# Attention and table-decoded feed-forward on 8 cores: transfers reordered in the prologue, at the turn to Q and in the down stage

## The chip, the cores and the metric

The kernel runs on the 8 cores of one Trainium2 chip. The metric is the device time in microseconds of the slowest core, the median of several runs.

## What is computed

```python
xn = layernorm(x)                        # x: (2, 4096, 2048) f32
Q = relu(xn @ Wq.T + bq) * decay         # 16 heads of 128, decay over the position
K = relu(xn @ Wk.T + bk) * decay
V = xn @ Wv.T + bv
KV, Ksum = K^T V, sum of K over positions        # per head
att = (Q @ KV) / (Q @ Ksum + 1e-6) @ Wo.T + bo
gate, up = xn @ lut[gate_idx].T, xn @ lut[up_idx].T   # 5504 x 2048 indices in 0..15
ffn = (silu(gate) * up) @ lut[down_idx].T
out = x + att + ffn
```

## The kernel before

Each core owns 1024 positions (8 tiles t of 128) of one batch element. Stage A computes K, V and KV for all 32 tiles of its sequence, 128 units u of 16 + 16 matmuls of 128x512 each; units 0 to 7 are the own tiles with the first quarter of the weights, units 8 to 31 the own tiles with the other three. Then come Q, the gate and up projections with the attention output between them, and the down stage, which gathers Wo and the down projection in PSUM in four column quarters q. In all stages ScalarE and VectorE decode the 129 index tiles `gi` into bf16 weights `wdec`: ScalarE writes "planes" (`pln`), VectorE takes their minimum (`L397`), and the tile goes out to `wh` and comes back as `wring` or `w3r`. How many planes are done by which unit or quarter is fixed by the tables `PL_A`, `PL_Q`, `PL_G`, `PL_D`. The sync queue and GpSimd's queue issue the transfers in program order, each with its waits.

Of the kernel before, what the change touches and what calls it, by code (L numbers as in the profile page):

```python
# [23 lines left out]
OT = 8  # L24
DC = 16
IC = 43
NG = 2 * IC
# [51 lines left out]
def planes_by_unit():  # L79
    out, n = [], PL_PRO  # L80
    for u in range(NU):
        if u >= 4:
            n += 2 if u < 6 else (4 if u % 5 == 0 else 3)
        out.append(n)
    return out


PL_PRO = 6
# [7 lines left out]
PL_D = [PL_G[-1] + 36 + 44 * q for q in range(4)]  # L96
# [9 lines left out]
PRE_K = [tile_at(PL_G[-1]) + d for d in (2, 9, 16, 23)]  # L106
GRP = [(0, 3), (3, 3), (6, 3), (9, 3), (12, 2), (14, 2)]


def build():  # L110
# [20 lines left out]
    with es:  # L131
# [189 lines left out]
        def dec_idx(eng, k):  # L321
            if k >= 2:
                eng.wait_ge(s_pl, PL0[k - 1])
                if vec_pairs(k - 2):
                    eng.wait_ge(s_mn, 7 * (k - 2) + (1, 1, VEC2 + 1)[vec_pairs(k - 2)])
            eng.dma_start(out=gi[k % 2][:], in_=gidx[k, :, :]).then_inc((s_gis if k < KW + 2 else s_gi)[k % 2], 16)  # L326
# [34 lines left out]
        def dec_code(vector, k):  # L361
            w32 = gi[k % 2][:].bitcast(I32)
            if k < KW + 2:
                vector.wait_ge(s_gis[k % 2], 16 * (k // 2 + 1))
            else:
                vector.wait_ge(s_gi[k % 2], 16 * ((k - KW) // 2))
            vector.tensor_scalar(w32, w32, 0x0E010E01, 0x30003000, ALU.bitwise_and,  # L367
                                 ALU.bitwise_or).then_inc(s_e, 1)
# [132 lines left out]
        def v_mm(tensor, u, nxt=None):  # L501
            t, j = unit(u)
            if t == 0 and j > 0:
                tensor.wait_ge(s_wv[j], 64)
            if u > 0:
                tensor.wait_ge(s_ve, u)
            for dc in range(DC):
                if u == 0 and dc % 4 == 0:
                    tensor.wait_ge(s_wv0[dc // 4], 16)
                if nxt is not None and dc == 8:  # L510
                    own_pe(tensor, nxt)
                i = tensor.matmul(pp[1][:], xT(t, dc), wv_bf[:, j, dc, :],  # L512
                                  start=(dc == 0), stop=(dc == DC - 1))
            i.then_inc(s_v, 1)
# [100 lines left out]
        with nc.Block() as blk:  # L615
            @blk.sync
            def _(sync):
# [4 lines left out]
                sync.dma_start(out=xts[1][:], in_=xb[128:256, :]).then_inc(s_x[1], 16)  # L622
                dec_idx(sync, 0)
                for t in (2, 3):
                    sync.wait_ge(s_wk0[2 * t - 3], 16)
                    sync.dma_start(out=xts[t][:], in_=xb[t * 128 : (t + 1) * 128, :]).then_inc(s_x[t], 16)
                dec_idx(sync, 1)
                sync.dma_start(out=bq_sb[:], in_=bq).then_inc(s_bq, 16)
                sync.dma_start(out=epc_sb[:], in_=epc).then_inc(s_ep, 16)
                for t in range(4, OT + 1):  # L630
                    sync.wait_ge(s_xn, 2 * (t - 3))
                    sync.dma_start(out=xts[x_slot(t)][:],
                                   in_=xb[t * 128 : (t + 1) * 128, :]).then_inc(s_x[x_slot(t)], 16)
                kd = 0
                for u in range(4, NU):
                    p, r = OT + (u - 28) // 4, (u - 28) % 4
                    if u >= 28 and r == 1 and p < NT:
                        xT_dma(sync, p)
                        if p + 1 < NT:
                            sync.dma_start(out=xts[0][:],  # L640
                                           in_=xb[(p + 1) * 128 : (p + 2) * 128, :]).then_inc(s_x[0], 16)
                    if u == 123:
                        sync.wait_ge(s_xn, 2 * NT)
                        sync.dma_start(out=bv_sb[:], in_=bv).then_inc(s_bv, 16)
                    while PL0[kd + 1] <= PL_A[u]:
                        if kd < KW:
                            dec_idx(sync, kd + 2)
                        dec_out(sync, kd)
                        kd += 1
                while kd < KS:  # L650
                    dec_out(sync, kd)
                    kd += 1
# [40 lines left out]
            def _(gpsimd):  # L693
# [11 lines left out]
                gpsimd.wait_ge(s_x[2], 16)  # L705
# [3 lines left out]
                for j in range(1, 4):  # L709
                    if j == 1:  # L710
                        gpsimd.wait_ge(s_x[1], 32)
                    elif j == 3:
                        gpsimd.wait_ge(s_xn, 2 * OT)
# [11 lines left out]
                for u in range(8, NU):  # L725
# [6 lines left out]
                    while kd < KS and PL0[kd + 1] <= PL_A[u]:  # L732
                        dec_idx(gpsimd, kd + 2)
                        kd += 1
                while kd < KS:
                    dec_idx(gpsimd, kd + 2)
                    kd += 1
                for k in range(KS, NK):
# [3 lines left out]
                    if k == tile_at(PL_G[36]):  # L742
                        for i in range(2):
                            gpsimd.wait_ge(s_oT, 2 * OT)
                            gpsimd.dma_start(out=wos[i][:], in_=wo[0, :, i * 4096 : (i + 1) * 4096]).then_inc(s_wos[i], 16)
                    for q in range(4):
                        if k == PRE_K[q]:
                            if q < 3:
                                for i in range(2):
                                    s = 2 * (q + 1) + i  # L750
                                    if s == 2:
                                        gpsimd.wait_ge(s_u, NG)
                                    else:
                                        gpsimd.wait_ge(s_ch, wo_free(s - 3))
                                    gpsimd.dma_start(out=wos[s % 3][:],
                                                     in_=wo[q + 1, :, i * 4096 : (i + 1) * 4096]).then_inc(s_wos[s % 3], 16)
# [7 lines left out]
            def _(scalar):  # L764
# [3 lines left out]
                for t in range(4):  # L768
                    ln_root(scalar, t)
                    ln_norm_act(scalar, t)  # L770
                    if t >= 2:
                        scalar.wait_ge(s_sc8, 1)
                        dec_act(scalar, t)
                    own_evict_a(scalar, t)
                    own_evict_b(scalar, t)
                ln_root(scalar, 4)
                ln_norm_act(scalar, 4)
                dec_act(scalar, 4)
                v_evict(scalar, 0)
                own_evict_a(scalar, 4)  # L780
                dec_act(scalar, 5)
                v_evict(scalar, 1)
                ln_root(scalar, 5)
                ln_norm_act(scalar, 5)
                v_evict(scalar, 2)
                dec_act(scalar, 6)
                own_evict_a(scalar, 5)
                v_evict(scalar, 3)
                ln_root(scalar, 6)
                ln_norm_act(scalar, 6)  # L790
                for u in range(4, NU):
                    if u > 28 and u % 4 == 1 and u < NU - 4:
# [6 lines left out]
                    if u == 4:  # L799
                        ln_root(scalar, 7)  # L800
                        ln_norm_act(scalar, 7)
# [13 lines left out]
            def _(vector):  # L815
# [30 lines left out]
                ln_stats(vector, 0)  # L846
                ln_scale(vector, 0)
                ln_stats(vector, 1)
                ln_scale(vector, 1)
                dec_code(vector, 0)  # L850
                ln_stats(vector, 2)
                ln_scale(vector, 2)
# [3 lines left out]
                ln_stats(vector, 3)  # L856
                ln_scale(vector, 3)
                dec_dve(vector, 3)
                k_evict(vector, 1)
                ln_stats(vector, 4)  # L860
                ln_scale(vector, 4)
                dec_dve(vector, 4)
                own_evict_b(vector, 4)
                ln_stats(vector, 5)
                dec_dve(vector, 5)
                ln_scale(vector, 5)
                k_evict(vector, 2)
                vector.drain()
                k_evict(vector, 3)
                ln_stats(vector, 6)  # L870
                own_evict_b(vector, 5)
                ln_scale(vector, 6)
                dec_dve(vector, 6)
                for u in range(4, NU):
                    if u == 8:
                        vector.wait_ge(s_bk, 16)
                    p, r = OT + (u - 28) // 4, (u - 28) % 4
                    k_evict(vector, u)
                    if u in (4, 5):
                        dec_dve(vector, PL_A[u] - 1)  # L880
                        if u == 4:
                            ln_stats(vector, 7)
                        own_evict_b(vector, u + 2)
                        if u == 4:
                            ln_scale(vector, 7)
# [52 lines left out]
            def _(tensor):  # L938
# [9 lines left out]
                v_mm(tensor, 0, 4)  # L948
# [4 lines left out]
                v_mm(tensor, 3, 5)  # L953
                kv_mm(tensor, 2)
                for u in range(4, NU):
                    k_mm(tensor, u)
                    v_mm(tensor, u, u + 2 if u < 6 else None)
# [43 lines left out]
                for q in range(4):  # L1001
                    def mm(t, c):
                        if c < WCH:
                            s = 2 * q + c // 8
                            if c % 8 == 0:
                                tensor.wait_ge(s_wos[s % 3], 16 * (s // 3 + 1))
# [98 lines left out]
```

## Times and profile before

| | before |
|---|---|
| time, median of 3 runs | 2175.44 us (2175.15 to 2189.67) |
| profiled execution | 2173.9 us, span 2172.4 us |
| TensorE matmul busy | 2079.5 us (96%) |
| VectorE busy | 1826.6 us (84%) |
| ScalarE busy | 1931.6 us (89%) |
| GpSimd busy | 168.5 us (8%) |
| DMA share, 30 to 40, 60 to 80, 80 to 100 us | 0.98, 1.05, 1.03 |
| DMA share, 990 to 1000, 1010 to 1020 us | 1.04, 1.04 |
| granted clock, 1000 to 1010 us | 0.58 |
| TensorE busy, 1000 to 1100 us | 88.39 us |
| plane minimum, VectorE L397, mean of one | 1225 ns |
| index code, VectorE L367, mean of one | 686 ns |
| pair on VectorE, L372 and L375, mean of one | 754 and 813 ns |
| plane on ScalarE, L355, mean of one | 2087 ns |

Times are microseconds from the start of the span unless marked ns. "Busy" doesn't count issues of DMAs and waits. The DMA share is the mean busy share of the 16 DMA engines. The granted clock is a share of TensorE's full speed. A wait is put down to what came last.

### The profile page before, as it was taken

How to read it: one execution, taken by the hardware profiler on the slowest of the kernel's cores; microseconds unless marked ns; L12 is line 12 of the kernel's file. 1: busy time of each engine (PE TensorE's matmuls, PEld its weight loads, DVE VectorE, ACT ScalarE, POOL GpSimd, SP SyncE). 2: the span in 40 equal slices, each digit the busy share in tenths (PEclk: the TensorE clock that was granted, in tenths of full speed). 3: DMA queues.
4: the chain of work that ended last, by engine and by line, in shares of the span. 5: the costliest groups of instructions: out<-in, count | busy, mean ns of one | idle time of the engine just before them, and what ended most of it. 6: DMA issues, size and time to landing. Idle time of an engine off the chain costs nothing.

```text
span 2172.4 us, 31029 instructions; the slowest of 8 cores (2160.6 to 2172.4 us)
## 1 busy us (share of the span) xinstructions
PE 2079.5 (96%) x10177; PEld 961.1 (44%) x10177; DVE 1826.6 (84%) x2171; ACT 1931.6 (89%) x1168; POOL 168.5 (8%) x294
## 2 busy tenths in 40 slices
PE   5899999999999999996999999999999999999996
PEld 2444444444444444443444444444444444444442
DVE  4677889888888899884998898989988988798995
ACT  4799999999999999995999999999999997878894
POOL 1200000000000000010000000000001011111110
PEclk9999999999999999998999999999999999999998
DMA  9991144453344434359134444434346387868663
GB/s 224 203 176 68 62 114 127 122 120 95 115 113 126 126 96 136 98 135 177 68 109 144 146 146 136 146 130 152 136 146 182 119 223 206 226 176 236 192 167 116
DMA packets 133313, 311.42 MB, mean 143 GB/s; under 512 B 59682, under 2 KB 59810, under 8 KB 127906
## 3 DMA queue, kind: packets, MB, share of 16 engines
q0 software_dynamic: 40032, 141.05, 25.7%
q1 hardware_dynamic: 93122, 168.38, 25.3%
q8 instruction: 84, 1.38, 0.3%
q14 instruction: 75, 0.61, 0.1%
HBM read 254.87 MB, written 76.02 MB: 152 GB/s over the span
## 4 chain that ended last, share of the span: by engine, by line
PE 53%; DVEq 19%; DVE 10%; DMA 8%; ACT 5%; issue 5%; POOL 0%; ACTq 0%; POOLq 0%; SPq 0%
PE kvb L990 20%; PE pp L512 13%; DVEq L396 13%; PE pp L497 6%; PE ps_o L497 6%; DMA gi<-gidx 5%; DVE wdec L397 5%; ACT pln L355 4%; PE pp L990 4%; DVEq L371 2%; DVEq L521 2%; DVE wdec L372 2%; DMA wv_bf<-wv 1%; DVE st L409 1%; DVEq L410 1%
## 5 line engine op out<-in xcount | busy, mean ns | idle before, releaser
L355 ACT ACTIVATE pln<-gi,bi,sc 128x2048 uint16<-128x2048 bf16 x870 | 1765.9, 2087 | 148.6 <-DVE wdec L397 147.4
L397 DVE TENSOR_TENSOR wdec<-wdec,pln 128x2048 uint16<-128x2048 uint16 x903 | 1106.0, 1225 | 127.6 <-ACT pln L355 47.6
L990 PE MATMUL kvb<-xown,wring 128*128 128x512 bf16 x2304 | 508.3, 379 | 0.0
L512 PE MATMUL pp<-wv_bf,xmid 128*128 128x512 bf16 x1536 | 348.8, 380 | 15.8 <-ACT vbuf L531 15.6
L990 PEld LDWEIGHTS kvb<-xown,wring 128*128 128x128 bf16 x2304 | 223.2, 98 | 259.5 <-issue 0.4
L512 PEld LDWEIGHTS pp<-wv_bf,xmid 128*128 128x128 bf16 x1536 | 149.3, 98 | 202.9 <-issue 27.8
L1015 PE MATMUL kvb<-w3r,hT 128*128 128x512 bf16 x860 | 213.4, 383 | 21.9 <-DMA w3r<-wh 21.9
L326 POOL DMA_DIRECT2D gi<-gidx x119 | 68.5, 576 | 1612.6 <-ACT pln L355 1065.2
L497 PE MATMUL pp<-wk_bf,xmid 128*128 128x512 bf16 x768 | 173.5, 379 | 0.0
L497 PE MATMUL ps_o<-wk_bf,xmid 128*128 128x512 bf16 x768 | 173.5, 379 | 0.0
L1015 PEld LDWEIGHTS kvb<-w3r,hT 128*128 128x128 bf16 x860 | 84.7, 99 | 126.4 <-issue 27.2
L367 DVE TENSOR_SCALAR gi<-gi 128x1024 int32<-128x1024 int32 x129 | 88.5, 686 | 53.1 <-DMA gi<-gidx 52.8
L512 PE MATMUL pp<-wv_bf,xown 128*128 128x512 bf16 x512 | 119.4, 386 | 5.6 <-DMA wv_bf<-wv 3.6
L497 PEld LDWEIGHTS pp<-wk_bf,xmid 128*128 128x128 bf16 x768 | 73.2, 98 | 79.3
L497 PEld LDWEIGHTS ps_o<-wk_bf,xmid 128*128 128x128 bf16 x768 | 72.2, 97 | 79.4
L990 PE MATMUL pp<-xown,wring 128*128 128x512 bf16 x448 | 101.2, 379 | 0.0
L1015 PE MATMUL pp<-w3r,hT 128*128 128x512 bf16 x344 | 100.5, 388 | 0.0
L375 DVE TENSOR_SCALAR wdec<-wdec,hi,lo 128x2048 uint16<-128x2048 uint16 x108 | 87.9, 813 | 8.5
L372 DVE TENSOR_SCALAR wdec<-gi,swi 128x1024 int32<-128x1024 int32 x108 | 81.4, 754 | 11.5 <-issue 1.6
L409 DVE BATCH_NORM_STATS2 st<-xt 128x6 f32<-128x512 f32 x128 | 78.9, 679 | 13.8 <-DMA xt<-xb 13.6
L531 ACT CAST vbuf<-pp 128x512 bf16<-128x512 f32 x128 | 73.3, 573 | 18.3 <-PE pp L512 18.1
L971 PE MATMUL pp<-xown,wq_bf 128*128 128x512 bf16 x336 | 76.0, 384 | 7.1 <-DVE QT L898 7.1
(115 smaller groups left out, 1483.9 us busy)
## 6 DMA issues: line engine op xcount, KB each, us to landing
gi<-gidx POOLq DMA_DIRECT2D x119, 512.0 KB, 4.3
wring<-wh SPq DMA_DIRECT2D x86, 512.0 KB, 3.5
wh<-wdec POOLq DMA_DIRECT2D x69, 512.0 KB, 3.2
xt<-xb SPq DMA_DIRECT2D x32, 1024.0 KB, 8.1
wh<-wdec SPq DMA_DIRECT2D x60, 512.0 KB, 3.4
w3r<-wh SPq DMA_DIRECT2D x43, 512.0 KB, 6.7
wk_bf<-wk POOLq DMA_DIRECT2D x16, 512.0 KB, 28.5
wv_bf<-wv POOLq DMA_DIRECT2D x16, 512.0 KB, 39.7
```

What stands on the lines that cost most here:

```text
L355: scalar.activation(out[:], gi[k % 2][:].bitcast(BF16), AF.Abs, bias=bi8[:, p : p + 1], scale=sc8[:, p : p + 1]).then_inc(s_pl, 1)
L367: vector.tensor_scalar(w32, w32, 0x0E010E01, 0x30003000, ALU.bitwise_and, ALU.bitwise_or).then_inc(s_e, 1)
L372: vector.tensor_scalar(w[:].bitcast(I32), gi[k % 2][:].bitcast(I32), swi[:, i : i + 1], None, ALU.bitwise_xor)
L375: vector.tensor_scalar(w[:], w[:], hi[:, i : i + 1], lo[:, i : i + 1], ALU.mult, ALU.max)
L396: vector.drain()
L397: vector.tensor_tensor(wdec[k % 2][:], wdec[k % 2][:], pln[(7 * k + m) % NS][:], ALU.min).then_inc(s_mn, 1)
L409: vector.bn_stats(st6[:, c, :], x_t[:, c * 512 : (c + 1) * 512])
L497: i = tensor.matmul(kb[:], xT(t, dc), wk_bf[:, j, dc, :], start=(dc == 0), stop=(dc == DC - 1))
L512: i = tensor.matmul(pp[1][:], xT(t, dc), wv_bf[:, j, dc, :], start=(dc == 0), stop=(dc == DC - 1))
L971: i = tensor.matmul(qbank[g % 3][:], wq_bf[:, j, dc, c0 : c0 + 128], xown[:, dc, h2 * 512 : (h2 + 1) * 512], start=(dc == 0), stop=(dc == ...
L990: i = tensor.matmul(bank[g % 6][:], wring[k % 3][:, dc * 128 : (dc + 1) * 128], xown[:, dc, h2 * 512 : (h2 + 1) * 512], start=(dc == 0), s ...
L1015: return tensor.matmul(dbank[t][:], hT[:, ic, t * 128 : (t + 1) * 128], w3r[n3 % NW3][:, r * 512 : (r + 1) * 512], start=False, stop=(ic = ...
```

## The change

In the prologue the x tiles 2 and 3 are issued at once, index tile 0 after the second quarter of Wv's first slice, tile 1 after x tile 5; GpSimd's waits on x before Wv and before the next Wk slice go. Six planes fewer are decoded by unit 6; ScalarE and VectorE put the normalization of x before decoding. From seven units before the end of stage A to the end of Q (`KA` to `KS`), the sync queue issues the index tiles, which GpSimd's queue did. The halves of Wo (1 MB in SBUF each) are cut in two, and the four pieces issued with four successive tiles. `PL_D`, the planes done before each quarter's eviction, is 40, 85, 130, 175 behind `PL_G[-1]` instead of 36, 80, 124, 168.

```diff
@@ -80,12 +80,12 @@
     out, n = [], PL_PRO
     for u in range(NU):
         if u >= 4:
-            n += 2 if u < 6 else (4 if u % 5 == 0 else 3)
+            n += 1 if u < 7 else (4 if u % 5 == 0 else 3)
         out.append(n)
     return out
 
 
-PL_PRO = 6
+PL_PRO = 4
 KW = 8
 PL_A = planes_by_unit()
 PL_Q = [PL_A[-1] + 13 * (g + 1) // 8 for g in range(2 * H)]
@@ -93,7 +93,7 @@
 while PL0[KS + 2] <= PL_Q[-1]:
     KS += 2
 PL_G = [PL_Q[-1] + 6 * (ic + 1) + (ic + 1) // 8 for ic in range(IC)]
-PL_D = [PL_G[-1] + 36 + 44 * q for q in range(4)]
+PL_D = [PL_G[-1] + 40 + 45 * q for q in range(4)]
 NCH = WCH + IC
 NEV = NCH - 8 - (WCH - 1) + 1
 
@@ -104,6 +104,19 @@
 
 
 PRE_K = [tile_at(PL_G[-1]) + d for d in (2, 9, 16, 23)]
+KA = tile_at(PL_A[NU - 7]) + 2
+
+
+def gi_sync(k):
+
+    return k < KW + 2 or KA <= k < KS + 2
+
+
+def gi_count(k):
+
+    return sum(1 for i in range(k % 2, k + 1, 2) if gi_sync(i) == gi_sync(k))
+
+
 GRP = [(0, 3), (3, 3), (6, 3), (9, 3), (12, 2), (14, 2)]
 
 
@@ -323,7 +336,7 @@
                 eng.wait_ge(s_pl, PL0[k - 1])
                 if vec_pairs(k - 2):
                     eng.wait_ge(s_mn, 7 * (k - 2) + (1, 1, VEC2 + 1)[vec_pairs(k - 2)])
-            eng.dma_start(out=gi[k % 2][:], in_=gidx[k, :, :]).then_inc((s_gis if k < KW + 2 else s_gi)[k % 2], 16)
+            eng.dma_start(out=gi[k % 2][:], in_=gidx[k, :, :]).then_inc((s_gis if gi_sync(k) else s_gi)[k % 2], 16)
 
         def dec_out(eng, k):
             eng.wait_ge(s_mn, 7 * (k + 1))
@@ -360,10 +373,7 @@
 
         def dec_code(vector, k):
             w32 = gi[k % 2][:].bitcast(I32)
-            if k < KW + 2:
-                vector.wait_ge(s_gis[k % 2], 16 * (k // 2 + 1))
-            else:
-                vector.wait_ge(s_gi[k % 2], 16 * ((k - KW) // 2))
+            vector.wait_ge((s_gis if gi_sync(k) else s_gi)[k % 2], 16 * gi_count(k))
             vector.tensor_scalar(w32, w32, 0x0E010E01, 0x30003000, ALU.bitwise_and,
                                  ALU.bitwise_or).then_inc(s_e, 1)
 
@@ -507,7 +517,7 @@
             for dc in range(DC):
                 if u == 0 and dc % 4 == 0:
                     tensor.wait_ge(s_wv0[dc // 4], 16)
-                if nxt is not None and dc == 8:
+                if nxt is not None and dc == 4:
                     own_pe(tensor, nxt)
                 i = tensor.matmul(pp[1][:], xT(t, dc), wv_bf[:, j, dc, :],
                                   start=(dc == 0), stop=(dc == DC - 1))
@@ -620,20 +630,25 @@
                 sync.dma_start(out=eye_sb[:], in_=eye_in).then_inc(s_eye, 16)
                 sync.dma_start(out=dk_sb[:], in_=dkc).then_inc(s_dk, 16)
                 sync.dma_start(out=xts[1][:], in_=xb[128:256, :]).then_inc(s_x[1], 16)
+                for t in (2, 3):
+                    sync.dma_start(out=xts[t][:], in_=xb[t * 128 : (t + 1) * 128, :]).then_inc(s_x[t], 16)
+                sync.wait_ge(s_wv0[1], 16)
                 dec_idx(sync, 0)
-                for t in (2, 3):
-                    sync.wait_ge(s_wk0[2 * t - 3], 16)
-                    sync.dma_start(out=xts[t][:], in_=xb[t * 128 : (t + 1) * 128, :]).then_inc(s_x[t], 16)
-                dec_idx(sync, 1)
-                sync.dma_start(out=bq_sb[:], in_=bq).then_inc(s_bq, 16)
-                sync.dma_start(out=epc_sb[:], in_=epc).then_inc(s_ep, 16)
-                for t in range(4, OT + 1):
+                for t in range(4, OT):
                     sync.wait_ge(s_xn, 2 * (t - 3))
-                    sync.dma_start(out=xts[x_slot(t)][:],
-                                   in_=xb[t * 128 : (t + 1) * 128, :]).then_inc(s_x[x_slot(t)], 16)
+                    sync.dma_start(out=xts[t % 4][:],
+                                   in_=xb[t * 128 : (t + 1) * 128, :]).then_inc(s_x[t % 4], 16)
+                    if t == 5:
+                        dec_idx(sync, 1)
                 kd = 0
                 for u in range(4, NU):
                     p, r = OT + (u - 28) // 4, (u - 28) % 4
+                    if u == 12:
+                        sync.dma_start(out=bq_sb[:], in_=bq).then_inc(s_bq, 16)
+                        sync.dma_start(out=epc_sb[:], in_=epc).then_inc(s_ep, 16)
+                        sync.wait_ge(s_xn, 10)
+                        sync.dma_start(out=xts[0][:],
+                                       in_=xb[OT * 128 : (OT + 1) * 128, :]).then_inc(s_x[0], 16)
                     if u >= 28 and r == 1 and p < NT:
                         xT_dma(sync, p)
                         if p + 1 < NT:
@@ -643,11 +658,12 @@
                         sync.wait_ge(s_xn, 2 * NT)
                         sync.dma_start(out=bv_sb[:], in_=bv).then_inc(s_bv, 16)
                     while PL0[kd + 1] <= PL_A[u]:
-                        if kd < KW:
+                        if gi_sync(kd + 2):
                             dec_idx(sync, kd + 2)
                         dec_out(sync, kd)
                         kd += 1
                 while kd < KS:
+                    dec_idx(sync, kd + 2)
                     dec_out(sync, kd)
                     kd += 1
                 for k in range(NG):
@@ -702,14 +718,11 @@
                     gpsimd.dma_start(out=wk_bf[:, 0, 4 * c : 4 * c + 4, :],
                                      in_=wk[0, :, c * 2048 : (c + 1) * 2048]).then_inc(s_wk0[c], 16)
                 gpsimd.dma_start(out=bk_bf[:, 0:512], in_=bk[:, 0:512]).then_inc(s_bk0, 16)
-                gpsimd.wait_ge(s_x[2], 16)
                 for c in range(4):
                     gpsimd.dma_start(out=wv_bf[:, 0, 4 * c : 4 * c + 4, :],
                                      in_=wv[0, :, c * 2048 : (c + 1) * 2048]).then_inc(s_wv0[c], 16)
                 for j in range(1, 4):
-                    if j == 1:
-                        gpsimd.wait_ge(s_x[1], 32)
-                    elif j == 3:
+                    if j == 3:
                         gpsimd.wait_ge(s_xn, 2 * OT)
                     for c in range(4):
                         gpsimd.dma_start(out=wk_bf[:, j, 4 * c : 4 * c + 4, :],
@@ -730,30 +743,28 @@
                             gpsimd.dma_start(out=wq_bf[:, j, 4 * c : 4 * c + 4, :],
                                              in_=wq[j, :, c * 2048 : (c + 1) * 2048]).then_inc(s_wq[j], 16)
                     while kd < KS and PL0[kd + 1] <= PL_A[u]:
-                        dec_idx(gpsimd, kd + 2)
+                        if not gi_sync(kd + 2):
+                            dec_idx(gpsimd, kd + 2)
                         kd += 1
-                while kd < KS:
-                    dec_idx(gpsimd, kd + 2)
-                    kd += 1
                 for k in range(KS, NK):
                     if k + 2 < NK:
                         dec_idx(gpsimd, k + 2)
                     dec_out(gpsimd, k)
-                    if k == tile_at(PL_G[36]):
-                        for i in range(2):
-                            gpsimd.wait_ge(s_oT, 2 * OT)
-                            gpsimd.dma_start(out=wos[i][:], in_=wo[0, :, i * 4096 : (i + 1) * 4096]).then_inc(s_wos[i], 16)
+                    c = k - tile_at(PL_G[36])
+                    if 0 <= c < 4:
+                        gpsimd.wait_ge(s_oT, 2 * OT)
+                        gpsimd.dma_start(out=wos[c // 2][:, c % 2 * 4 : c % 2 * 4 + 4, :],
+                                         in_=wo[0, :, c * 2048 : (c + 1) * 2048]).then_inc(s_wos[c // 2], 16)
                     for q in range(4):
-                        if k == PRE_K[q]:
-                            if q < 3:
-                                for i in range(2):
-                                    s = 2 * (q + 1) + i
-                                    if s == 2:
-                                        gpsimd.wait_ge(s_u, NG)
-                                    else:
-                                        gpsimd.wait_ge(s_ch, wo_free(s - 3))
-                                    gpsimd.dma_start(out=wos[s % 3][:],
-                                                     in_=wo[q + 1, :, i * 4096 : (i + 1) * 4096]).then_inc(s_wos[s % 3], 16)
+                        c = k - PRE_K[q]
+                        if q < 3 and 0 <= c < 4:
+                            s = 2 * (q + 1) + c // 2
+                            if s == 2:
+                                gpsimd.wait_ge(s_u, NG)
+                            else:
+                                gpsimd.wait_ge(s_ch, wo_free(s - 3))
+                            gpsimd.dma_start(out=wos[s % 3][:, c % 2 * 4 : c % 2 * 4 + 4, :],
+                                             in_=wo[q + 1, :, c * 2048 : (c + 1) * 2048]).then_inc(s_wos[s % 3], 16)
                         if PRE_K[q] <= k < PRE_K[q] + 4:
                             for t in (2 * (k - PRE_K[q]), 2 * (k - PRE_K[q]) + 1):
                                 gpsimd.wait_ge(s_xo[t], 16 * (q + 1))
@@ -765,30 +776,35 @@
                 scalar.wait_ge(s_lut, 16)
                 scalar.copy(lut_b[:], lut_s[:]).then_inc(s_lb, 1)
                 scalar.wait_ge(s_cst, 1)
-                for t in range(4):
+                for t in range(2):
                     ln_root(scalar, t)
                     ln_norm_act(scalar, t)
-                    if t >= 2:
-                        scalar.wait_ge(s_sc8, 1)
-                        dec_act(scalar, t)
                     own_evict_a(scalar, t)
                     own_evict_b(scalar, t)
+                for t in (2, 3):
+                    ln_root(scalar, t)
+                    ln_norm_act(scalar, t)
+                for t in (2, 3):
+                    own_evict_a(scalar, t)
+                    own_evict_b(scalar, t)
+                scalar.wait_ge(s_sc8, 1)
+                dec_act(scalar, 2)
+                v_evict(scalar, 0)
+                dec_act(scalar, 3)
                 ln_root(scalar, 4)
+                v_evict(scalar, 1)
                 ln_norm_act(scalar, 4)
-                dec_act(scalar, 4)
-                v_evict(scalar, 0)
+                v_evict(scalar, 2)
+                ln_root(scalar, 5)
                 own_evict_a(scalar, 4)
-                dec_act(scalar, 5)
-                v_evict(scalar, 1)
-                ln_root(scalar, 5)
                 ln_norm_act(scalar, 5)
-                v_evict(scalar, 2)
-                dec_act(scalar, 6)
+                v_evict(scalar, 3)
+                dec_act(scalar, PL_PRO)
                 own_evict_a(scalar, 5)
-                v_evict(scalar, 3)
-                ln_root(scalar, 6)
-                ln_norm_act(scalar, 6)
                 for u in range(4, NU):
+                    if u in (4, 5):
+                        ln_root(scalar, u + 2)
+                        ln_norm_act(scalar, u + 2)
                     if u > 28 and u % 4 == 1 and u < NU - 4:
                         dec_act(scalar, PL_A[u - 1] + 1)
                         ln_root(scalar, OT + (u - 28) // 4)
@@ -796,9 +812,6 @@
                     v_evict(scalar, u)
                     if u in (4, 5):
                         own_evict_a(scalar, u + 2)
-                    if u == 4:
-                        ln_root(scalar, 7)
-                        ln_norm_act(scalar, 7)
                 dec_act(scalar, PL_Q[-1])
                 for ic in range(IC):
                     for h2 in range(2):
@@ -843,46 +856,35 @@
                     vector.tensor_scalar(swi[:, i : i + 1], swt[:, i : i + 1],
                                          0x30003000 + i * 0x02000200, None, ALU.bitwise_or)
                 vector.drain().then_inc(s_sc8, 1)
-                ln_stats(vector, 0)
-                ln_scale(vector, 0)
-                ln_stats(vector, 1)
-                ln_scale(vector, 1)
-                dec_code(vector, 0)
-                ln_stats(vector, 2)
-                ln_scale(vector, 2)
+                for t in range(4):
+                    ln_stats(vector, t)
+                    ln_scale(vector, t)
                 vector.wait_ge(s_bk0, 16)
                 vector.wait_ge(s_dk, 16)
                 k_evict(vector, 0)
-                ln_stats(vector, 3)
-                ln_scale(vector, 3)
-                dec_dve(vector, 3)
+                vector.drain()
                 k_evict(vector, 1)
+                dec_code(vector, 0)
+                dec_dve(vector, 2)
                 ln_stats(vector, 4)
                 ln_scale(vector, 4)
-                dec_dve(vector, 4)
+                k_evict(vector, 2)
+                ln_stats(vector, 5)
+                ln_scale(vector, 5)
+                k_evict(vector, 3)
                 own_evict_b(vector, 4)
-                ln_stats(vector, 5)
-                dec_dve(vector, 5)
-                ln_scale(vector, 5)
-                k_evict(vector, 2)
-                vector.drain()
-                k_evict(vector, 3)
-                ln_stats(vector, 6)
+                dec_dve(vector, PL_PRO)
                 own_evict_b(vector, 5)
-                ln_scale(vector, 6)
-                dec_dve(vector, 6)
                 for u in range(4, NU):
                     if u == 8:
                         vector.wait_ge(s_bk, 16)
                     p, r = OT + (u - 28) // 4, (u - 28) % 4
+                    if u in (4, 5):
+                        ln_stats(vector, u + 2)
+                        ln_scale(vector, u + 2)
                     k_evict(vector, u)
                     if u in (4, 5):
-                        dec_dve(vector, PL_A[u] - 1)
-                        if u == 4:
-                            ln_stats(vector, 7)
                         own_evict_b(vector, u + 2)
-                        if u == 4:
-                            ln_scale(vector, 7)
                     else:
                         dec_dve(vector, PL_A[u - 1] + 1)
                         if u >= 28 and p < NT:
@@ -945,16 +947,16 @@
                 for t in range(3):
                     k_mm(tensor, t, t + 1)
                 k_mm(tensor, 3)
-                v_mm(tensor, 0, 4)
+                v_mm(tensor, 0)
                 v_mm(tensor, 1)
                 kv_mm(tensor, 0)
                 v_mm(tensor, 2)
                 kv_mm(tensor, 1)
-                v_mm(tensor, 3, 5)
+                v_mm(tensor, 3, 4)
                 kv_mm(tensor, 2)
                 for u in range(4, NU):
-                    k_mm(tensor, u)
-                    v_mm(tensor, u, u + 2 if u < 6 else None)
+                    k_mm(tensor, u, u + 1 if u < 7 else None)
+                    v_mm(tensor, u)
                     kv_mm(tensor, u - 1)
                 tensor.wait_ge(s_ke, NU - 1)
                 for h in range(H):
@@ -1003,7 +1005,7 @@
                         if c < WCH:
                             s = 2 * q + c // 8
                             if c % 8 == 0:
-                                tensor.wait_ge(s_wos[s % 3], 16 * (s // 3 + 1))
+                                tensor.wait_ge(s_wos[s % 3], 32 * (s // 3 + 1))
                             return tensor.matmul(dbank[t][:], OTs[:, c, t * 128 : (t + 1) * 128],
                                                  wos[s % 3][:, c % 8, :], start=(c == 0), stop=False,
                                                  skip_group_check=True)
```

## Rows read from the trace of the kernel before

**Rows 1.** Timeline of TensorE, 0 to 160 us: start, duration, instruction, idle time and its releaser.

```profile
16.35 1.87 PE L497 MATMUL pp<-wk_bf,xown 128*128 128x512 bf16 x4 [1.39 <-ACT xown L442]
...
62.37 1.42 PE L512 MATMUL pp<-wv_bf,xown 128*128 128x512 bf16 x4 [3.56 <-DMA wv_bf<-wv]
...
80.62 3.61 PE L497 MATMUL kvb<-wk_bf,xown 128*128 128x512 bf16 x16
```

**Rows 2.** Waits of TensorE, 900 to 1110 us: total, times, longest.

```profile
PE kvb L544 <- ACT vbuf L531: 10.9, 1, 10.9
PE pp L971 <- DVE QT L898: 7.1, 4, 5.5
```

**Rows 3.** Waits of all engines, 1750 us to the end.

```profile
PE kvb L1015 <- DMA w3r<-wh: 21.9, 4, 9.8
DVE gi L367 <- DMA gi<-gidx: 21.5, 4, 8.2
```

## The prediction

> TensorE is busy 96% of the span, so only its idle stretches can be won, and three of them lie where the change acts.
>
> Prologue. V of unit 0 waits for Wv until 62.37 us, and unit 4 starts at 80.62 [rows 1]. DMA is saturated there (share 0.98 to 1.05 from 30 to 100 us, in the table), so order is what counts: two index tiles move behind, and x2, x3 and Wv no longer wait for one another. I take V of unit 0 about 10 us earlier. The first matmul (16.35 us) doesn't move. With fewer planes among the early units the lead should hold through unit 8: -10 us.
>
> Turn to Q. The index tile stands behind Wq; VectorE and ScalarE stall, and TensorE behind them for 10.9 and 7.1 us [rows 2]. The granted clock falls to 0.58 of full speed for 10 us, another 3 or so. Index tiles by the sync queue come beside Wq: -18 us.
>
> Down stage. TensorE waits 21.9 us for decoded tiles, so decoding sets the end; VectorE loses 21.5 us to late index tiles, whose issue stands behind Wo [rows 3]. Wo in smaller pieces should save some 17 of these. But six planes, a tile's worth, are moved from the early units into this stage. By the table a tile costs VectorE 7 x 1.225 + 0.686 + 2 x (0.754 + 0.813), or 12.4 us, and about 13.3 with its drains. Net -4 us, not the whole -21.9. The new PL_D follows both shifts and costs nothing.
>
> Sum: -32, less 2 us for index tiles still late beside Wq: 2175 - 30 = 2145 us.
>
> The strongest way to no gain: index tiles remain late in the down stage (+13 net there) and x4 to x7 run late beside the second weight slices, so the prologue gives nothing, while the turn to Q gains only half; this ends at about 2179 us.
>
> I expect 2145 us, 8 times in 10 between 2131 and 2163; faster by over 1% 0.68, within 1% 0.28, slower by over 1% 0.04.

## The result and the profile after

The kernel took 2143.85 us (2143.66 to 2144.64, 4 runs) against 2176.19 us before (2175.15 to 2189.67, 4 runs); the ratio is 0.9841, 95% interval 0.9807 to 0.9874. The profiled execution took 2143.66 us, span 2142.0 us on core 0 (before: core 1).

Where the time went is seen best by stages. The table is worked out from the traces: the start of the first matmul of each stage (of its weight load for Q, gate/up and down), and of the last plane minimum (the `TENSOR_TENSOR` on `wdec`), on each core; each entry is the median over the eight cores, in us (medians don't add up exactly). On the chips of the experiments below, pairs of cores were often some 20 us late, in the kernel before as well (in the one traced case at a granted clock of 0.81 from 38 to 198 us), so those runs are read by these stages, with the times of executions without such a pair beside them.

| stretch | before | after | difference |
|---|---|---|---|
| start to unit 4 | 79.8 | 68.0 | -11.8 |
| unit 4 to unit 8 | 30.9 | 34.0 | +3.1 |
| unit 8 to the first Q matmul | 876.6 | 877.4 | +0.8 |
| Q stage | 132.5 | 112.5 | -20.0 |
| gate/up stage | 608.6 | 608.4 | -0.2 |
| down stage to the last plane minimum | 413.5 | 408.2 | -5.3 |
| from there to the end | 27.5 | 26.8 | -0.7 |
| span, median core | 2169.6 | 2136.6 | -33.0 |

The timeline of TensorE after, core 0, 0 to 160 us (start, duration, instruction, idle time before it and its releaser), answers to [rows 1]:

```profile
16.82 1.87 PE L507 MATMUL pp<-wk_bf,xown 128*128 128x512 bf16 x4 [1.39 <-ACT xown L452]
...
44.90 3.61 PE L507 MATMUL pp<-wk_bf,xown 128*128 128x512 bf16 x16
48.34 3.62 PE L522 MATMUL pp<-wv_bf,xown 128*128 128x512 bf16 x16
...
70.54 0.40 PE L554 MATMUL kvb<-vbuf,kbuf 128*128 128x129 bf16 x4
```

V of unit 0 now runs in one piece at 48.34 us; before, its last four matmuls started at 62.37 (on core 1). The group at 70.54 is the last before unit 4. K of unit 0 starts no earlier.

The waits of TensorE after, 900 to 1110 us, answer to [rows 2]: neither the 10.9 us before the last unit's KV nor the 7.1 us in Q is left. The second line is a new, small wait for the first gate tile.

```profile
PE pp L522 <- ACT vbuf L541: 2.5, 3, 1.3
PE kvb L992 <- DMA wring<-wh: 1.5, 1, 1.5
```

The stretch view of the same core (busy time and count of PE, PEld, DVE, ACT and POOL, granted clock, DMA share, GB/s) has the clock at 1.00 where it was 0.58, with the DMA engines as full as before. Before, core 1, and after, core 0:

```profile
1000.00:1010.00 10.00, 5.76 (x22) 2.55 (x23) 7.67 (x14) 10.00 (x7) 0.00 (x0) 0.58 1.01 161
1000.00:1010.00 10.00, 9.95 (x47) 4.55 (x47) 7.61 (x10) 10.00 (x7) 0.00 (x0) 1.00 1.03 228
```

The waits after, 1750 us to the end, answer to [rows 3]. VectorE hardly waits for index tiles, but TensorE still waits 20.0 us for the last down tiles. Of VectorE's 13.6 us for TensorE, all but 0.6 come after the last plane minimum.

```profile
PE kvb L1017 <- DMA w3r<-wh: 20.0, 4, 9.1
DVE xo L935 <- PE kvb L1017: 13.6, 6, 8.9
...
DVE gi L377 <- DMA gi<-gidx: 1.0, 1, 1.0
```

For the experiments on the down stage below, VectorE's waits on core 0 up to the last plane minimum are needed. Before, 1690 to 2145 us, it had none for TensorE:

```profile
DVE gi L367 <- DMA gi<-gidx: 23.5, 3, 10.2
DVE wdec L397 <- ACT pln L355: 10.5, 19, 0.9
```

After, 1690 to 2120 us:

```profile
DVE wdec L407 <- ACT pln L368: 12.5, 22, 0.8
DVE xo L935 <- PE pp L1017: 1.6, 2, 1.0
DVE xo L935 <- PE ps_o L1017: 1.1, 2, 0.8
DVE gi L377 <- DMA gi<-gidx: 1.0, 1, 1.0
...
DVE xo L935 <- PE kvb L1017: 0.6, 1, 0.6
```

### The profile page after: what moved, and what is told of

It is laid out like the page before. It is cut to its first block, busy times and chain, and to the rows that moved or that the text cites. A ratio compares the mean times of both kernels' runs of the same rounds, so it can differ in the third digit from the quotient of the medians.

```text
span 2142.0 us, 30840 instructions; the slowest of 8 cores (2132.5 to 2142.0 us)
## 1 busy us (share of the span) xinstructions
PE 2055.2 (96%) x9976; PEld 958.1 (45%) x10177; DVE 1828.8 (85%) x2171; ACT 1931.3 (90%) x1168; POOL 168.1 (8%) x292
## 4 chain that ended last, share of the span: by engine, by line
PE 69%; DVEq 12%; DVE 7%; ACT 4%; issue 4%; DMA 3%; SPq 0%; POOL 0%; ACTq 0%; POOLq 0%
PE kvb L992 23%; PE pp L522 13%; DVEq L406 7%; PE kvb L1017 7%; PE ps_o L507 6%; PE pp L507 6%; PE pp L992 4%; ACT pln L368 4%; PE pp L1017 3%; DVE wdec L407 3%; PE kvb L1009 2%; DVEq L531 2%; DMA wv_bf<-wv 2%; PE ps_o L1017 1%; DVEq L381 1%
## 5 line engine op out<-in xcount | busy, mean ns | idle before, releaser
L339 POOL DMA_DIRECT2D gi<-gidx x109 | 64.2, 589 | 1569.9 <-ACT pln L368 1026.9
L377 DVE TENSOR_SCALAR gi<-gi 128x1024 int32<-128x1024 int32 x129 | 88.7, 688 | 12.7 <-DMA gi<-gidx 12.2
L522 PEld LDWEIGHTS pp<-wv_bf,xown 128*128 128x128 bf16 x512 | 50.1, 99 | 66.8 <-issue 8.8
```

What stands on the lines that cost most here:

```text
L522: i = tensor.matmul(pp[1][:], xT(t, dc), wv_bf[:, j, dc, :], start=(dc == 0), stop=(dc == DC - 1))
```

## What held the index tile at the turn to Q

GpSimd's timeline of the kernel before, core 0, shows the order in its queue:

```profile
963.37 2.12 POOL L730 DMA_DIRECT2D wq_bf<-wq  x4 [8.60 <-PE pp L497]
970.53 2.75 POOL L730 DMA_DIRECT2D wq_bf<-wq  x4 [5.04 <-PE ps_o L497]
973.27 0.54 POOL L326 DMA_DIRECT2D gi<-gidx  x1
977.96 1.05 POOL L730 DMA_DIRECT2D wq_bf<-wq  x2 [4.16 <-PE pp L497]
979.32 1.05 POOL L730 DMA_DIRECT2D wq_bf<-wq  x2 [0.30 <-issue]
985.11 2.12 POOL L730 DMA_DIRECT2D wq_bf<-wq  x4 [4.73 <-PE ps_o L497]
987.18 0.57 POOL L326 DMA_DIRECT2D gi<-gidx  x1
```

VectorE on the same core and in the same kernel:

```profile
994.45 0.69 DVE L367 TENSOR_SCALAR gi<-gi 128x1024 int32<-128x1024 int32 x1 [13.49 <-DMA gi<-gidx]
1022.50 0.69 DVE L367 TENSOR_SCALAR gi<-gi 128x1024 int32<-128x1024 int32 x1 [11.75 <-DMA gi<-gidx]
```

The tile issued at 973.27 is used 21 us later, the one issued at 987.18 35 us later, after the whole of Wq. By the landing times in the trace the queue works them off in order: the first tile, issued behind eight of the sixteen transfers of Wq, lands at 994.4 us, between the eighth (992.5) and the ninth (997.5); the second lands at 1022.4, behind the sixteenth (1021.2). ScalarE then has no tile to decode, and since it also evicts V, and VectorE evicts Q, both in program order, TensorE stops with them. Its waits on the same core, 900 to 1110 us:

```profile
PE kvb L544 <- ACT vbuf L531: 8.3, 1, 8.3
PE pp L971 <- DVE QT L898: 7.0, 4, 5.4
```

## The experiments

Six kernels, each with one part of the change undone, doubled or alone. Stages are medians over the cores of the profiled execution, worked out as above.

**The turn to Q undone.** GpSimd issues the index tiles again, behind Wq.

```diff
-    return k < KW + 2 or KA <= k < KS + 2
+    return k < KW + 2
```

> Index tiles around the turn to Q issued again by GpSimd's queue behind Wq; all else as after the change. Theory A (the position of the index tiles behind Wq in that queue makes the stall): from the first Q matmul to the first gate/up matmul 113 us become about 132 again, VectorE waits some 25 us for index tiles between 960 and 1110 us, and the kernel takes 2144 + 19 = 2163 us. Theory B (the stall goes because the decoding plan is six planes later and the tile boundaries moved off Wq's transfers): that stretch stays at 113 to 117 us and the kernel at about 2145 us.

The time was 2156.5 and 2157.9 us (median of all ten runs 2179.8). The Q stage took 125.6 us, 13.1 more than after the change: Theory A's direction, two thirds of its size. TensorE waits once for a Q eviction, 9.1 us on core 0. Waits of VectorE, core 0, 960 to 1110 us:

```profile
DVE gi L377 <- DMA gi<-gidx: 16.6, 3, 14.2
```

One long wait (14.2 us) and two short ones, where the kernel before has two long ones (13.49 and 11.75). GpSimd's timeline of this run shows index tiles issued at 956.1, 971.3 and 986.9 us: the first is ahead of three of Wq's four slices, and the third, behind them all, is needed late enough to cost 0.56 us. So how many tiles are caught depends on where their boundaries fall among Wq's slices.

**The turn to Q alone.** The kernel before, with only `gi_sync`, `gi_count` and the index tiles from `KA` to `KS` on the sync queue.

```diff
+KA = tile_at(PL_A[NU - 7]) + 2
+def gi_sync(k):
+    return k < KW + 2 or KA <= k < KS + 2
...
-            eng.dma_start(out=gi[k % 2][:], in_=gidx[k, :, :]).then_inc((s_gis if k < KW + 2 else s_gi)[k % 2], 16)
+            eng.dma_start(out=gi[k % 2][:], in_=gidx[k, :, :]).then_inc((s_gis if gi_sync(k) else s_gi)[k % 2], 16)
```

> The kernel before with one part of the change: the sync queue issues the index tiles from seven units before the end of stage A to the end of Q, beside Wq in GpSimd's queue. Theory A (order behind Wq is the whole loss at the turn): the Q stage takes 113 us instead of 132, all later stages as before, the kernel 2156 us. Theory B (a third of the gain, 6 us, came from the decoding plan being six planes later, as undoing the queue alone gave back only 13 us): the Q stage takes 117 to 120 us, the kernel 2160 to 2164 us.

The time was 2155.0 us against 2175.9 for the kernel before, run beside it, ratio 0.9881 (0.9779 to 0.9984). The Q stage took 110.6 us, 21.9 less than before; all other stretches stayed within 1.0 us of before. Theory A holds and Theory B falls: the later decoding plan is not needed for this gain. On core 0, VectorE has no wait for an index tile between 960 and 1110 us, and its clock and DMA row reads

```profile
1000.00:1010.00 10.00, 10.00 (x49) 4.51 (x47) 9.54 (x13) 8.93 (x5) 0.00 (x0) 1.00 1.02 223
```

The DMA engines are as busy as before. Of the index tiles issued between 960 and 1030 us on core 0, five land here 3.3 to 10.7 us after their issue (median 9.8); in the kernel before, three took 10.4 to 35.2 us (median 21.1). Order, not bandwidth, was lacking.

**The order of the prologue's transfers undone**, with the new order of compute and the fewer planes kept.

```diff
-                for t in (2, 3):
-                    sync.dma_start(out=xts[t][:], in_=xb[t * 128 : (t + 1) * 128, :]).then_inc(s_x[t], 16)
-                sync.wait_ge(s_wv0[1], 16)
                 dec_idx(sync, 0)
+                for t in (2, 3):
+                    sync.wait_ge(s_wk0[2 * t - 3], 16)
+                    sync.dma_start(out=xts[t][:], in_=xb[t * 128 : (t + 1) * 128, :]).then_inc(s_x[t], 16)
+                dec_idx(sync, 1)
...
+                gpsimd.wait_ge(s_x[2], 16)
...
+                    if j == 1:
+                        gpsimd.wait_ge(s_x[1], 32)
```

> The order of the prologue's transfers as before (index tiles 0 and 1 early, x2 and x3 behind Wk's quarters, Wv behind x2, the second Wk slice behind x5), with the new order of compute and the fewer planes kept. Theory A (order of transfers): unit 4 starts near 80 us instead of 68, unit 8 near 111 instead of 102, the kernel 2144 + 8 = 2152 us. Theory B (fewer planes and the layer norm ahead of decoding make the gain): unit 8 stays within 2 us of 102, the kernel at about 2145 us.

The time was 2155.9 us (2152.6 to 2157.6, 4 runs). Unit 4 started at 80.2 and unit 8 at 114.2 us, 12.2 later than after the change; the stages behind stayed within 0.6 us of after. TensorE, core 1:

```profile
55.39 1.86 PE L522 MATMUL pp<-wv_bf,xown 128*128 128x512 bf16 x4 [3.73 <-DMA wv_bf<-wv]
61.88 1.87 PE L522 MATMUL pp<-wv_bf,xown 128*128 128x512 bf16 x4 [4.62 <-DMA wv_bf<-wv]
```

Theory A holds and was too low: unit 8 comes 3.5 us later than in the kernel before (110.7), so with the old order of transfers the new order of compute costs that much, and the new order of transfers is worth 12 us on top of it. The new order of transfers under the old order of compute was not run. From unit 4 to unit 8 this run takes 34.0 us like the kernel after: the 3.1 us more there come with the order of compute. The traces split them alike on all cores: TensorE's waits for a normalized tile are 1.6 us instead of 0.3, and the other 1.8 are the transposes of one more tile (48 instructions instead of 32).

**Wo in halves again**, each pair with one tile.

```diff
-                    c = k - tile_at(PL_G[36])
-                    if 0 <= c < 4:
-                        gpsimd.wait_ge(s_oT, 2 * OT)
-                        gpsimd.dma_start(out=wos[c // 2][:, c % 2 * 4 : c % 2 * 4 + 4, :],
-                                         in_=wo[0, :, c * 2048 : (c + 1) * 2048]).then_inc(s_wos[c // 2], 16)
+                    if k == tile_at(PL_G[36]):
+                        for i in range(2):
+                            gpsimd.wait_ge(s_oT, 2 * OT)
+                            gpsimd.dma_start(out=wos[i][:], in_=wo[0, :, i * 4096 : (i + 1) * 4096]).then_inc(s_wos[i], 16)
...
```

> Wo again in two transfers of 1 MB with one tile, all else as after. Theory A (the index tile stuck behind Wo costs VectorE time that decides the end): VectorE's waits for index tiles in the down stage rise from 1 to about 20 us, from the first down matmul to the last plane minimum 408 become 420 to 427 us, and the kernel takes 2156 to 2163 us. Theory B (the down stage gained from the new split of planes PL_D, and the waits for index tiles are absorbed where VectorE waits for TensorE anyway): under 4 us, about 2146 us.

The time was 2162.0 to 2166.9 us in five runs (median of all ten 2175.8). The down stage to the last minimum took 429.0 us, 20.8 more than after; the cores lay between 421.8 and 433.9. On core 0, which had 15.7 more, the waits of VectorE from 1690 to 2120 us are

```profile
DVE gi L377 <- DMA gi<-gidx: 21.3, 3, 8.6
DVE wdec L407 <- ACT pln L368: 10.5, 19, 0.8
DVE wdec L407 <- issue: 0.9, 2, 0.5
DVE wdec L382 <- issue: 0.4, 1, 0.4
```

Theory A holds, and on the median core the cost is above its range.

**Six more planes left to the down stage.**

```diff
-            n += 1 if u < 7 else (4 if u % 5 == 0 else 3)
+            n += 1 if u < 7 else (4 if u % 5 == 0 and u > 38 else 3)
```

> Six more planes taken from stage A (units 10, 15, 20, 25, 30 and 35 decode three instead of four) and so left for the down stage. Theory A (VectorE's decoding sets the end, a tile's worth costs about 13 us there): the down stage grows by 11 to 13 us; stage A gives back at most 3; the kernel takes 2152 to 2157 us. Theory B (the waits of VectorE for TensorE in the down stage, 21.5 us in all, absorb it): 2143 to 2147 us.

The time was 2155.2 and 2157.7 us (median of all five runs 2175.2). The down stage took 426.7 us to the last minimum, 18.5 more; stage A from unit 8 gave back 2.4 and the Q stage 1.9. Theory A holds in kind, but the cost is above 13. Theory B counted 21.5 us of VectorE's waits for TensorE; of these 18.2 lie behind the last plane minimum, where there is nothing left to decode. Core 0, VectorE, same stretch:

```profile
DVE xo L935 <- PE kvb L1017: 4.8, 1, 4.8
DVE gi L377 <- DMA gi<-gidx: 2.4, 1, 2.4
DVE xo L935 <- PE pp L1017: 1.3, 2, 1.0
DVE xo L935 <- PE ps_o L1017: 1.1, 2, 0.8
```

VectorE waits 7.2 us for TensorE at evictions; after the change this core has 3.3 (1.6, 1.1 and 0.6) and 1.0 for index tiles. The six planes at 13.3 us (an estimate; the last three index tiles after the change are issued 13.3 and 13.4 us apart), 3.9 us more at evictions and 1.4 more for index tiles make 18.6; the core measured 18.8 (427.0 against 408.2).

**PL_D as before.**

```diff
-PL_D = [PL_G[-1] + 40 + 45 * q for q in range(4)]
+PL_D = [PL_G[-1] + 36 + 44 * q for q in range(4)]
```

> Only PL_D as before (36 + 44 q behind the end of the gate/up stage), all else as after. Theory A (VectorE must not reach an eviction before TensorE has finished the quarter, or it idles while decoding is what sets the end): it gets to the first three evictions 4, 5 and 6 planes earlier, about 2.2 us a plane; its waits for TensorE there rise from about 3 us to 10 to 16, and the down stage to the last plane minimum grows from 408 to 416 to 421 us; the kernel takes 2152 to 2157 us. Theory B (the numbers don't matter, since the last tile's decoding starts as soon as buffers allow): within 2 us of after, 2142 to 2146 us.

The time was 2160.0 us (2159.0 at the least), ratio 0.9905 (0.9864 to 0.9945) against 2175.9 before. The down stage took 423.9 us to the last minimum, 15.7 more, above Theory A's range. Core 0, VectorE, same stretch:

```profile
DVE xo L935 <- PE kvb L1017: 12.2, 3, 5.4
...
DVE xo L935 <- PE pp L1017: 2.8, 3, 1.0
DVE gi L377 <- DMA gi<-gidx: 2.7, 2, 1.8
DVE xo L935 <- PE ps_o L1017: 2.5, 3, 0.8
```

At evictions VectorE waits 17.5 us instead of 3.3, and 2.7 instead of 1.0 for index tiles, but 11.3 instead of 12.5 for ScalarE's planes: 14.7 us more, against 15.2 more measured on this core.

## Why the prediction was right, and where a term was off

The prediction was 2145 us, 30 us less than before; the kernel took 2143.85 us instead of 2176.19, 32.3 less. It was a sum of three stages: -10 for the start of the kernel, -18 for the turn to Q, -4 for the down stage, and 2 us held back. Stage times here are medians over the eight cores of a profiled execution.

**The main cause: the turn to Q.** Of the 33.0 us that the span of the median core lost, 20.0 were lost in the Q stage, from the first Q matmul to the first gate matmul (132.5 to 112.5 us). The index tiles stood behind Wq in GpSimd's queue. On core 0 of the kernel before, VectorE waited 13.49 and 11.75 us for two of them, ScalarE had nothing to decode, and TensorE, whose results the two evict, stopped for 8.3 and 7.0 us (10.9 and 7.1 on core 1). The change has the sync queue issue the tiles. The kernel before with this part alone took 2155.0 us against 2175.9, with a Q stage of 110.6 us and all other stages within 1.0 us of before. The DMA engines were as busy in that stretch with the change (share 1.03, against 1.01 before), yet an index tile issued there landed in a median of 10.1 us on core 0 instead of 21.1 (9.8 with this part alone). The Trainium skill, in "DMA: Bandwidth & Descriptors", section "Queues, rings and completion order", says that each queue has its own ring on each DMA engine, that the engine takes turns between the queues that have work, and, of SyncE's and ScalarE's queues, that a ring is consumed in order. The landings agree, in GpSimd's queue too: the first late tile landed between the eighth and the ninth of the sixteen transfers of Wq, the second behind the last. The same page, in "Issuing engines are not separate DMA queues", says that issuing from several engines only saves issue time. For the bytes moved this trace agrees, but for the latency of a small transfer beside a long series it doesn't: here another queue was worth 20.9 us of the kernel's time.

The mechanism was forecast; the size was put too low. The term was -18 and the 2 us were held back for index tiles still late beside Wq, in all 16 against the 20.0 measured. The parts that the prediction named, waits of 10.9 and 7.1 us and a clock worth about 3, add up to 21, not 18. On core 1 of the kernel before the clock was granted at the lower of its two levels (1.2 GHz) for 10.2 us from 998.1 us and for 3.4 us from 1028.8; it fell each time while TensorE stood idle, for 10.88 and 5.52 us; after the change it is at the upper level through the whole stretch. The median core waited 16.4 us in its Q stage, so of the 21.9 us that this part alone gains, some 5 are left for the clock (an estimate, from this difference). The full change also has a small new loss there: TensorE waits 1.2 to 2.7 us for the first gate tile at the end of the stage, which it doesn't with this part alone. That is most of the 1.9 us between 112.5 and 110.6.

**Start of the kernel: -10 forecast, -8.7 measured at the start of unit 8.** It was argued from the saturated DMA engines: the V matmuls of unit 0 wait for Wv, whose transfers stand behind index tiles and behind waits on x. These matmuls did end some 12 us earlier, and unit 4 started 11.8 us earlier. The step that was off is that this lead would hold: the next four units took 34.0 us instead of 30.9. Of these 3.1 us, 1.8 are the transposes of a third x tile that now lie in them, and 1.3 are longer waits for normalized tiles. With the old order of transfers under the new order of compute, unit 8 came 12.2 us later than after the change and 3.5 later than before. So the order of transfers is worth 12.2, and the new order of compute, with the fewer planes, takes 3.5 back.

**Down stage: -4 forecast, -6.0 measured (-5.3 to the last plane minimum, -0.7 behind it), out of terms that were each too small or left out.** That decoding on VectorE sets the end was right: TensorE still waits 20.0 us for the last tiles, and what a run added to VectorE's waits in this stage came back in its length: on core 0, 15.0 us more waiting with the halves of Wo put back made it 15.7 longer, and 14.7 more with the old `PL_D` 15.2.

- Wo in smaller pieces was to save 17 of VectorE's waits for index tiles. On core 0 these waits fell from 23.5 to 1.0 us. With the halves of Wo put back, they were 21.3 us again on that core and the stage to the last plane minimum took 429.0 us instead of 408.2: 20.8 on the median core, 15.7 on core 0.
- Six planes were put at 13.3 us. Six further ones moved there cost 18.5 us. Of it 13.3 is decoding by that estimate; on core 0 the rest is 3.9 us more of VectorE waiting for TensorE at evictions and 1.4 more for index tiles, in all 18.6 against 18.8 measured.
- "The new PL_D", the later places of the evictions in VectorE's program, was to cost nothing. It doesn't cost, but the step missed that it is needed: with the old places alone the stage took 423.9 us, 15.7 more. With the stalls gone VectorE reached the evictions before TensorE had finished the quarters, and on core 0 waited 17.5 us there instead of 3.3. Stalls and these waits take each other's place in the traces of that core: 23.5 us for index tiles and none at evictions before; 21.3 and none with the halves of Wo put back under the new places.

These terms don't add up one by one. On core 0 the balance of the change is 22.5 us fewer for index tiles, 3.3 more at evictions, 2.0 more for ScalarE's planes, 0.8 fewer in small waits and 13.3 for the six planes: -4.7, against -5.3 measured. No run has the smaller pieces with the old places and without the six planes, so what each part would give alone in the kernel before is not shown.

**How near the sum came is in part luck.** The start gained 1.3 us less than forecast, the turn 4.0 more than the term less the reserve, the down stage 2.0 more, and the slowest core gained less than the median one (30.4 against 33.0 us of span). After the change three cores reach Q at about 985 us and the other five at 977 to 981. Cores 0 and 7 are 2 to 3 us late at unit 8 already, and the three have one longer stop each in stage A. On core 0 ScalarE waited 3.20 us at 454 us until the store of a decoded tile to `wh` was done, TensorE then 4.42 us for an eviction by ScalarE (1.12 on core 1), and the clock was at its lower level for 3.4 us behind it; on core 7 the two waits are 2.73 and 3.95 us, at 895 and 900 us. Why that store is late on some cores stays open.

**The counter-case didn't come.** It was that index tiles stay late in the down stage, and that the x tiles 4 to 7 run late beside the second weight slices. VectorE waited 1.0 us for index tiles in the down stage, and the x tiles held TensorE for at most 0.53 us at a time on core 1, 1.6 us in all. What stays open beside the above is why, on the kernel after, undoing the queue alone costs 13.1 us and not 20.0: the issue times show fewer tiles caught behind Wq on core 0, but no run moved the tile boundaries alone.

## What to carry to other kernels

A small transfer that feeds a decoding chain shouldn't share a queue with a long series of weights: with full DMA engines another queue cut its landing from 21.1 to 9.8 us here, with no more bandwidth, and 20.9 us of the kernel's time. When stalls are removed from an engine that sets the end, look at every place where its program waits for another engine: work split to fit the old stalls leaves it waiting there instead (15.7 us here), so the two have to be changed together. And when work is moved from an early stage to a late one, price it by the late stage's limiting engine, waits included (18.5 us for six planes, 13.3 of it decoding by estimate).

## What was not expected of the hardware

Undoing one queue assignment cost 13.1 us in one version of the kernel, while adding it to the other gained 21.9. In both versions the queue worked its transfers off in the order of issue, so which tile is caught depends on where its boundary falls among the slices of Wq: in the one, a tile issued at 956.1 us on core 0 was ahead of three of the four slices and the next two, behind three and four slices, were waited for 14.2 and 0.56 us; in the other, the tiles issued at 973.3 and 987.2 us, behind two and four slices, were waited for 13.49 and 11.75 us.
